# The last group of routed weights split by transfers, its four downs in three passes, the last unit's on halves of the tokens

## The chip, the cores and the metric

One Trainium2 chip, all 8 of its cores, each with the same program on its own 512 of 4096 tokens. No core talks to another. The metric is the device time in microseconds of the slowest core.

## What is computed

A layer norm without weights, and of its result `xn` two branches that are added to `x`: a linear recurrence over the 256 steps of each sequence with a complex state, and a mixture of 64 experts (hidden size 88) with 2 shared ones. Cut to what matters:

```python
xn = layernorm(x)
# recurrence: 128 complex states, h = lambda * h + B xn, out = Re(C h) + D * xn
# experts: 8 of 64 for each token, by scores of 8 groups
rw = route(xn, gate_w, gate_bias)              # weight of each expert for each token, mostly 0
expert_out = vmap(lambda g, u, d: (silu(xn @ g.T) * (xn @ u.T)) @ d.T)(Wg, Wu, Wd)
routed = einsum('eth,te->th', expert_out, rw)
out = x + recurrence(xn) + routed + mlp(xn, Sg, Su, Sd)   # 128 features
```

All experts are computed for all tokens and the weights multiply the hidden values.

## The kernel before

Features lie on the partitions, the 512 tokens of a core along the free axis. The hidden values are cut into U = 46 units of 128 rows: units 0 and 1 are the shared experts, 2 to 45 the routed ones, in 11 groups of four (group 0 is units 2 to 5, group 10, the last, units 42 to 45). A unit goes through gate and up on the tensor engine (PE), silu on ScalarE (ACT, `silu`), up times routing weight on VectorE (DVE, `up`), the product of both on DVE (`product`, in two halves of 256 tokens for the last unit: `last_product`), and down on PE (`down`), which sums over all units into PSUM `p_y`.

Precision is kept in one of two ways. "Three passes" (lines 987 to 992) split both operands into a rounded high part and a remainder, and run high x high, low weight x high, high weight x low as fp32r matmuls. All gates and ups go like that. A down either goes like that too (units in `SPLIT`) or is one matmul in full fp32 on unsplit operands (units in `FULL`: the shared ones and those of `FULL_GROUPS`, line 83, groups 0, 1 and 10); the trace records such a matmul as two.

For a unit in `SPLIT` ACT rounds the product (`hi`, line 655), behind `silu` of two units later, and the remainder comes from DVE (`unit_lo`, line 905, units in `DVE_LO`, whose product stays in the PSUM bank of their gate) or GpSimd (POOL, `lo`, line 523, units in `POOL_LO`). PE waits for it with `wait_lo`.

The weights of a group come to the chip as 768 KB and are split in one of two ways. Groups 0 to 3 and 10 are loaded raw by SP's queue; ACT rounds a block of 128x512 (`block_hi`, line 613) and POOL subtracts (`block_lo`, line 477); of groups 0, 1 and 10 only gate and up, the down staying raw. Group 10 takes the place of group 0 in `raw_w` (line 425), behind a wait for group 0's last down. Groups 4 to 9, `SUMMED_GROUPS`, are split by transfers: a DMA from POOL's queue rounds while loading (`high_part`, line 483, behind a wait for the last down of the group whose ring place it takes), ACT writes the negative (`negate`, line 632, 128x1536), and a second DMA from POOL's queue adds the weights to that (`low_part`, line 489, behind a wait for the negation).

Each engine's order is written out by hand: loops over the units with tables of what is done at which unit's slot (`SLOT_OF`, `HIGH_SLOT`, `NEGATE_SLOT`, `LOW_SLOT`, lines 287 to 290, and the steps of the recurrence). PE runs gate and up of unit u, then the downs that trail it by 5 units below unit 40 and by 4 from there (`DOWN_TRAIL`); at the end down 42, `join` (the output of the recurrence, 12 half-width matmuls, which open the two PSUM banks `p_last`), down 43 and `last_downs`, units 44 and 45 on halves of the tokens. DVE then adds `p_y` to the residual (`y_part`, line 957) and that to the two banks (line 961, two halves), and SP stores the halves.

A PSUM bank of a gate is free for the next unit when its product has been written elsewhere, or, for units in `DVE_LO`, when `unit_lo` is done (`wait_bank_free`, line 350). Unit 38 takes the gate bank of unit 34.

Of the kernel before, what the change touches and what calls it, by code (L numbers as in the profile page):

```python
# [17 lines left out]
F32 = mybir.dt.float32  # L18
F32R = mybir.dt.float32r
ALU = mybir.AluOpType  # L20
# [35 lines left out]
def build(nc, x_tok, x_feat, small, shared_down, lru_mats, routed, out):  # L56
# [5 lines left out]
    GROUPS, _, KINDS, GU, _ = routed.shape  # L62
# [7 lines left out]
    U = SC + GROUPS * GU  # L70
    W = GU * P
    BLOCKS = GROUPS * KINDS
    BANKS = 3
    RING = 6
    UP_RING = 3
    EARLY = 5
# [3 lines left out]

    HI_TRAIL = ((16, 3), (U, 2))
    DOWN_TRAIL = ((7, 7), (10, 6), (11, 5), (15, 4), (40, 5), (U, 4))
    FULL_GROUPS = (0, 1, GROUPS - 1)
    SUMMED_GROUPS = range(4, GROUPS - 1)
    W_RING = 5
    RAW_RING = 4
    HALF_T = T // 2
# [3 lines left out]
    with ctx:  # L91
# [6 lines left out]
        def sem(name):  # L98
            return ctx.enter_context(nc.semaphore(name))
# [35 lines left out]
        raw_w = sb("raw_w", [P, RAW_RING, KINDS, W])  # L135
# [26 lines left out]
        def part(k):  # L162
# [25 lines left out]
        p_last = [p_s, banks[GATE_BANK[U - 4]]]  # L188
# [39 lines left out]
        g_ready, u_ready, silu_ready, up_ready, hid_ready, hi_ready, lo_ready, y_done = (  # L228
            sem(s) for s in ("g_ready", "u_ready", "silu_ready", "up_ready", "hid_ready", "hi_ready", "lo_ready",
                             "y_done"))  # L230
        last_hid, half_done, carried_ready, part_ready, out_ready = (
            sem(s) for s in ("last_hid", "half_done", "carried_ready", "part_ready", "out_ready"))


        def half(h):
            return slice(h * HALF_T, (h + 1) * HALF_T)
# [21 lines left out]
        def group_source(i):  # L258
            return routed[i].rearrange("p k c m -> p (k c m)")
# [10 lines left out]
        def full_down(u):  # L270

            if u < SC:
                return raw_sdown[0:rows(u), u, :]
            i, c = divmod(u - SC, GU)
            return raw_block(i * KINDS + 2)[:, c * P:(c + 1) * P]

        def last_unit(i):
            return SC + GU * (i + 1) - 1
# [5 lines left out]
        FULL = [u for u in range(U) if u < SC or (u - SC) // GU in FULL_GROUPS]  # L284
        SPLIT = [u for u in range(U) if u not in FULL]
        HEAD_BLOCKS = [0, 1, 3, 4, 6, 7]
        SLOT_OF = {9: 7, 10: 8, 8: 9, 11: 10, BLOCKS - 3: U - 10, BLOCKS - 2: U - 9}
        HIGH_SLOT = {5: 4, 9: 5} | {GU * i - 12: i for i in SUMMED_GROUPS[2:]}
        NEGATE_SLOT = {11: 4} | {GU * i - 6: i for i in SUMMED_GROUPS[1:]}
        LOW_SLOT = {10: 4} | {GU * i - 7: i for i in SUMMED_GROUPS[1:]}  # L290
# [1 line left out]
        BLOCK_ORDER = HEAD_BLOCKS + LATER_BLOCKS  # L292

        DVE_LO = [u for u in SPLIT if u >= FOUR_GATES and u % 2 == 0 and u not in (28, 30)]
        POOL_LO = [u for u in SPLIT if u not in DVE_LO]

        def slot_blocks(u):
            return [b for b in LATER_BLOCKS if SLOT_OF[b] == u]
# [4 lines left out]
        def wait_block_lo(eng, b):  # L303
            if b // KINDS in SUMMED_GROUPS:
                eng.wait_ge(low_summed[b // KINDS], 16)
            elif b == 0:
                eng.wait_ge(first_lo_ready, 1)
            else:
                eng.wait_ge(w_lo_ready, BLOCK_ORDER.index(b))
# [14 lines left out]
        def wait_lo(eng, u):  # L324
            if u in DVE_LO:
                eng.wait_ge(lo_dve, DVE_LO.index(u) + 1)
            else:
                eng.wait_ge(lo_ready, POOL_LO.index(u) + 1)

        HID_ORDER = [5, 2, 6, 3, 7, 4] + list(range(8, U))  # L330

        def wait_hid(eng, u):

            if u < SC:
                eng.wait_ge(pre_ready, u + 1)
            else:
                eng.wait_ge(hid_ready, HID_ORDER.index(u) + 1)
# [49 lines left out]
        def hid_place(u):  # L387

            if u < EARLY:
                return early_silus[u][0:rows(u), :]  # L390
            return banks[GATE_BANK[u]][:, :] if u in DVE_LO else hid[:, u % RING, :]
# [12 lines left out]
        @block.sync  # L404
        def _(sp):
            for h in range(2):
                sp.dma_start(x_in[:, subs(h), :], x_tok[:, subs(h), :]).then_inc(x_loaded[h], 16)
            sp.dma_start(small_in[:, :], small).then_inc(small_loaded, 16)
            for kind in range(2):
                sp.dma_start(raw_block(kind), routed[0][:, kind].rearrange("p c m -> p (c m)")).then_inc(  # L410
                    first_loaded[kind], 16)
            sp.dma_start(raw_w[:, 1, :, :].rearrange("p k w -> p (k w)"),
                         routed[1].rearrange("p k c m -> p (k c m)")).then_inc(raw_loaded[1], 16)
            sp.dma_start(raw_sdown[:, :, :], shared_down).then_inc(sdown_loaded, 16)
            sp.dma_start(raw_block(2), routed[0][:, 2].rearrange("p c m -> p (c m)")).then_inc(first_down_loaded, 16)
            sp.dma_start(raw_lru[:, :, :], lru_mats).then_inc(lru_loaded, 16)
            for i in RAW_GROUPS[2:RAW_RING]:
                sp.dma_start(raw_w[:, i, :, :].rearrange("p k w -> p (k w)"), group_source(i)).then_inc(raw_loaded[i], 16)
            sp.dma_start(x_res[:, :], x_feat).then_inc(res_loaded, 16)


            for kind in range(2):
                wait_block_lo(sp, kind)
            sp.wait_ge(y_done, last_unit(0) + 1)
            sp.dma_start(raw_w[:, 0, :, :].rearrange("p k w -> p (k w)"), group_source(GROUPS - 1)).then_inc(
                raw_loaded[GROUPS - 1], 16)
            for h in range(2):
                sp.wait_ge(out_ready, h + 1)
                sp.dma_start(out[:, half(h)], y_out[:, half(h)]).then_inc(stored, 16)
            sp.wait_ge(stored, 32)  # L430

        @block.gpsimd
        def _(pool):
# [157 lines left out]
            def state_lo_im():  # L591
# [2 lines left out]
            between = {9: gamma, 15: clamp, 18: re_cos, 20: im_sin, 22: im_cos, 23: re_sin,  # L594
                       29: out_re_cos, 30: out_im_sin, 32: h_re, 33: out_re_sin, 34: out_im_cos, 36: h_im, 37: state_lo_re,
                       40: state_lo_im}
            for u in range(EARLY, U - GU):
                if u in LOW_SLOT:
                    low_part(LOW_SLOT[u])
                if u in HIGH_SLOT:  # L600
                    high_part(HIGH_SLOT[u])
                if u in POOL_LO:
                    lo(u)
                for b in slot_blocks(u):
                    block_lo(b)
                if u in between:
                    between[u]()

        @block.scalar
        def _(act):  # L610
# [44 lines left out]
            def hi(u):  # L655
                wait_hid(act, u)
                if u - RING in SPLIT:
                    act.wait_ge(y_done, u - RING + 1)
                act.copy(hid_parts[0][:, u % RING, :], hid_place(u)).then_inc(hi_ready, 1)  # L659

            def sine():

# [61 lines left out]
            for u in range(U):  # L724
                silu(u)
                if u < EARLY:
                    up_out(u)
                for v in trailing(u, HI_TRAIL):
                    if v in SPLIT:
                        hi(v)  # L730
                if u in DRIVE_OUT_SLOTS:
                    drive_out(DRIVE_OUT_SLOTS.index(u))
                for b in head.get(u, []) + slot_blocks(u):
                    block_hi(b)
                if u in NEGATE_SLOT:
                    negate(NEGATE_SLOT[u])
                if u == 8:
                    lru_hi()
                if u in recurrence:
                    recurrence[u]()  # L740

        @block.vector
        def _(dve):
# [72 lines left out]
            def last_product():  # L816
                u = U - 1
                wait_up(dve, u)
                dve.wait_ge(silu_ready, u + 1)
                wait_place_free(dve, u)  # L820
                for h in range(2):
                    dve.tensor_tensor(hid_place(u)[:, half(h)], banks[GATE_BANK[u]][:, half(h)],
                                      up_w[:, u % UP_RING, half(h)], ALU.mult).then_inc(last_hid, 1)
# [118 lines left out]
            for u in range(EARLY, U):  # L942
                up(u)
                for f, *k in recurrence.get(u, []):
                    f(*k)
                if u < U - 1:
                    product(u)
                if u - EARLY + SC < EARLY:
                    weighted(u - EARLY + SC)
                if u - 1 in DVE_LO:  # L950
                    unit_lo(u - 1)
            last_product()


            dve.wait_ge(carried_ready, 1)
# [9 lines left out]
        def _(pe):  # L965
# [21 lines left out]
            def three_passes(out_, hi_lo, moving, start, stop):  # L987
                w_hi, w_lo = hi_lo
                m_hi, m_lo = moving
                pe.matmul(out_, w_hi, m_hi, start=start, stop=False)  # L990
                pe.matmul(out_, w_lo, m_hi, start=False, stop=False)  # L991
                return pe.matmul(out_, w_hi, m_lo, start=False, stop=stop)  # L992
# [60 lines left out]

            def last_downs():

                wait_hid(pe, U - 2)
                for h in range(2):
                    pe.matmul(p_last[h][:, 0:HALF_T], full_down(U - 2), hid_place(U - 2)[:, half(h)], start=False,
                              stop=False)
                for h in range(2):  # L1060
                    pe.wait_ge(last_hid, h + 1)
                    pe.matmul(p_last[h][:, 0:HALF_T], full_down(U - 1), hid_place(U - 1)[:, half(h)], start=False,
                              stop=True).then_inc(half_done, 1)

            def drive(k):

# [118 lines left out]
```

## Time and profile before

| | us |
|---|---|
| time, median of 3 runs | 115.94 (115.37 to 115.99) |
| the profiled run's time | 115.37 |
| its span on the slowest core, first to last instruction | 113.6 |
| spans of the 8 cores | 113.1 to 113.6 |
| PE busy | 109.6 |
| VectorE, GpSimd, ScalarE busy | 83.8, 79.8, 69.7 |

All times below are from that run's slowest core, in microseconds from the start of its span. Matmuls are pipelined: each record lasts longer than the distance to the next, so a matmul's price is read from one start to the next. What the time has beyond the span lies before the first and behind the last instruction.

### The profile page before, as it was taken

What the parts mean: (1) busy time and instruction counts of PE and PEld (TensorE: products, weight loads), DVE (VectorE), ACT (ScalarE), POOL (GpSimd) and SP (SyncE); (2) the same over time, 40 slices, a digit from 0 to 9 for tenths busy, and PEclk for the clock granted to TensorE, in tenths of its full rate; (3) what the DMA queues carried; (4) which work ended last, traced back from release to release, by engine and by line L of the source; (5) the groups of instructions that cost most, each with busy time, mean ns of one, the idle gap of its engine ahead of it and who ended that gap; (6) DMA issues with size and microseconds to landing.
All of it is one profiled execution on the core that took longest, in us unless ns stands there. A gap on an engine that the chain in (4) does not pass through costs nothing.

```text
span 113.6 us, 1501 instructions; the slowest of 8 cores (113.1 to 113.6 us)
## 1 busy us (share of the span) xinstructions
PE 109.6 (96%) x451; PEld 81.8 (72%) x451; DVE 83.8 (74%) x173; ACT 69.7 (61%) x122; POOL 79.8 (70%) x86
## 2 busy tenths in 40 slices
PE   5999999999999999999999999999999999999990
PEld 2478788466566688878888878788887888878760
DVE  0879993999446459595885999999696696496531
ACT  4059999375254899699678676397448755633000
POOL 4427799999753497995879982479999998742000
PEclk9999999999999999999999999999999999999998
DMA  3999991002899676996998987946900000000002
GB/s 89 170 280 281 329 303 74 0 6 39 273 322 219 100 149 188 167 200 159 219 205 247 173 175 195 227 83 87 190 6 0 0 0 0 0 0 0 0 0 92
DMA packets 3895, 14.89 MB, mean 131 GB/s; under 512 B 432, under 2 KB 1200, under 8 KB 3888
## 3 DMA queue, kind: packets, MB, share of 16 engines
q0 software_dynamic: 1728, 9.44, 38.1%
q1 hardware_dynamic: 2160, 5.37, 16.5%
q8 instruction: 3, 0.05, 0.2%
q14 instruction: 4, 0.03, 0.1%
HBM read 14.54 MB, written 0.26 MB: 130 GB/s over the span
## 4 chain that ended last, share of the span: by engine, by line
PE 96%; DVE 1%; issue 0%; DVEq 0%
PE p_y L1046 9%; PE p_u L992 9%; PE p_u L990 9%; PE p_u L991 9%; PE p_g L990 8%; PE p_g L992 8%; PE p_g L991 8%; PE p_y L991 7%; PE p_y L990 7%; PE p_y L992 6%; PE p_y L970 4%; PE p_s L992 2%; PE p_s L990 2%; PE p_s L991 2%; PE p_s L1088 1%; DVE early_up L961 1%
## 5 line engine op out<-in xcount | busy, mean ns | idle before, releaser
L525 POOL TENSOR_TENSOR hid_lo<-hid,hid_hi 128x512 fp32r<-128x512 f32 x21 | 28.5, 1390 | 11.0 <-ACT hid_hi L659 11.0
L798 DVE TENSOR_TENSOR up_w<-p_u,weight_T 128x512 f32<-128x512 f32 x41 | 28.0, 682 | 10.2 <-PE p_u L992 8.5
L647 ACT ACTIVATE p_g<-p_g 128x512 f32<-128x512 f32 x34 | 19.9, 586 | 22.7 <-PE p_g L992 22.7
L990 PE MATMUL p_u<-x_hi,w_hi 128*128 128x512 f32 x43 | 17.1, 398 | 0.0
L992 PE MATMUL p_u<-x_lo,w_hi 128*128 128x512 f32 x43 | 17.1, 397 | 0.0
L991 PE MATMUL p_u<-x_hi,w_lo 128*128 128x512 f32 x43 | 17.0, 396 | 0.0
L990 PE MATMUL p_g<-x_hi,w_hi 128*128 128x512 f32 x36 | 16.5, 458 | 0.0
L813 DVE TENSOR_TENSOR hid<-p_g,up_w 128x512 f32<-128x512 f32 x22 | 15.1, 687 | 0.6
L480 POOL TENSOR_TENSOR w_lo<-raw_w,w_hi 128x512 fp32r<-128x512 f32 x11 | 14.1, 1291 | 1.2 <-ACT w_hi L617 1.2
L992 PE MATMUL p_g<-x_lo,w_hi 128*128 128x512 f32 x36 | 14.3, 396 | 0.0
L991 PE MATMUL p_g<-x_hi,w_lo 128*128 128x512 f32 x36 | 14.2, 395 | 0.0
L907 DVE TENSOR_TENSOR hid_lo<-p_g,hid_hi 128x512 fp32r<-128x512 f32 x11 | 7.6, 689 | 8.4 <-ACT hid_hi L659 8.4
L659 ACT CAST hid_hi<-hid 128x512 fp32r<-128x512 f32 x21 | 12.7, 611 | 0.9 <-DVE hid L813 0.9
L991 PE MATMUL p_y<-hid_hi,w_lo 128*128 128x512 f32 x32 | 12.7, 397 | 0.0
L990 PE MATMUL p_y<-hid_hi,w_hi 128*128 128x512 f32 x32 | 12.6, 393 | 0.0
L992 PE MATMUL p_y<-hid_lo,w_hi 128*128 128x512 f32 x32 | 12.6, 392 | 0.0
L1046 PE MATMUL p_y<-hid,raw_w 128*128 128x512 f32 x20 | 10.0, 592 | 0.0
L992 PEld LDWEIGHTS p_u<-x_lo,w_hi 128*128 128x128 f32 x43 | 8.1, 189 | 2.0
L635 ACT ACTIVATE w_lo<-w_hi 128x1536 fp32r<-128x1536 f32 x6 | 9.0, 1494 | 0.9 <-DMA w_hi<-routed 0.9
L990 PEld LDWEIGHTS p_g<-x_hi,w_hi 128*128 128x128 f32 x36 | 6.8, 188 | 3.8 <-issue 1.2
L991 PEld LDWEIGHTS p_u<-x_hi,w_lo 128*128 128x128 f32 x43 | 8.1, 188 | 1.9
L990 PEld LDWEIGHTS p_u<-x_hi,w_hi 128*128 128x128 f32 x43 | 8.1, 188 | 1.9
(180 smaller groups left out, 203.2 us busy)
## 6 DMA issues: line engine op xcount, KB each, us to landing
w_hi<-routed POOLq DMA_DIRECT2D x6, 768.0 KB, 7.0
w_lo<-routed POOLq DMA_DIRECT2D x6, 768.0 KB, 8.7
raw_w<-routed SPq DMA_DIRECT2D x4, 768.0 KB, 9.2
raw_w<-routed SPq DMA_DIRECT2D x3, 256.0 KB, 5.3
x_in<-x_tok SPq DMA_DIRECT2D x2, 128.0 KB, 2.3
raw_lru<-lru_mats SPq DMA_DIRECT2D x1, 256.0 KB, 8.6
x_res<-x_feat SPq DMA_DIRECT2D x1, 256.0 KB, 12.1
y_feat<-early_up SPq DMA_DIRECT2D x2, 128.0 KB, 1.9
```

The costliest lines, as they stand in the source:

```text
L480: pool.tensor_tensor(block_part(b, 1), raw_block(b), block_part(b, 0).bitcast(F32), ALU.subtract).then_inc(w_lo_ready, 1)
L525: pool.tensor_tensor(hid_parts[1][:, u % RING, :], hid[:, u % RING, :], hid_parts[0][:, u % RING, :].bitcast(F32), ALU.subtract).then_inc( ...
L635: act.activation(group_parts(i, 1), group_parts(i, 0).bitcast(F32), ACT.Copy, scale=-1.0).then_inc(negated, 1)
L647: act.activation(early_silus[u][0:rows(u), :] if u < EARLY else gate, gate, ACT.Silu).then_inc(silu_ready, 1)
L659: act.copy(hid_parts[0][:, u % RING, :], hid_place(u)).then_inc(hi_ready, 1)
L798: dve.tensor_tensor(up_w[:, u % UP_RING, :], banks[UP_BANK[u]][:, :], weight_T[:, :], ALU.mult).then_inc(up_ready, 1)
L813: dve.tensor_tensor(hid_place(u), banks[GATE_BANK[u]][:, :], up_w[:, u % UP_RING, :], ALU.mult).then_inc(hid_ready, 1)
L907: dve.tensor_tensor(hid_parts[1][:, u % RING, :], hid_place(u), hid_parts[0][:, u % RING, :].bitcast(F32), ALU.subtract).then_inc(lo_dve, 1)
L990: pe.matmul(out_, w_hi, m_hi, start=start, stop=False)
L991: pe.matmul(out_, w_lo, m_hi, start=False, stop=False)
L992: return pe.matmul(out_, w_hi, m_lo, start=False, stop=stop)
L1046: pe.matmul(p_y[:, :], full_down(u), hid_place(u), start=first, stop=last).then_inc(y_done, 1)
```

## The change

Group 10 moves from the raw groups to those split by transfers: `FULL_GROUPS` loses it, `SUMMED_GROUPS` gains it, and its two entries in `SLOT_OF` and SP's raw load go. By the formulas of the slot tables its high part is issued at POOL's slot 28, its negation runs at ACT's slot 34 and its low part is issued at POOL's slot 33. Its four units are in `SPLIT` now: 42 and 44 have their remainder from DVE, 43 from POOL (whose loop now runs to unit 44), and 45 is rounded by ACT and subtracted by DVE in two halves with semaphores of their own. Downs 42 and 43 become three passes of 512 tokens, downs 44 and 45 three passes for each half.

```diff
-    FULL_GROUPS = (0, 1, GROUPS - 1)
-    SUMMED_GROUPS = range(4, GROUPS - 1)
+    FULL_GROUPS = (0, 1)
+    SUMMED_GROUPS = range(4, GROUPS)
...
-        SLOT_OF = {9: 7, 10: 8, 8: 9, 11: 10, BLOCKS - 3: U - 10, BLOCKS - 2: U - 9}
+        SLOT_OF = {9: 7, 10: 8, 8: 9, 11: 10}
...
-        POOL_LO = [u for u in SPLIT if u not in DVE_LO]
+        POOL_LO = [u for u in SPLIT[:-1] if u not in DVE_LO]
...
-            for kind in range(2):
-                wait_block_lo(sp, kind)
-            sp.wait_ge(y_done, last_unit(0) + 1)
-            sp.dma_start(raw_w[:, 0, :, :].rearrange("p k w -> p (k w)"), group_source(GROUPS - 1)).then_inc(
-                raw_loaded[GROUPS - 1], 16)
...
-            for u in range(EARLY, U - GU):
+            for u in range(EARLY, U - 1):
                 if u in LOW_SLOT:
                     low_part(LOW_SLOT[u])
...
+            def last_hi():
+                u = U - 1
+                act.wait_ge(y_done, u - RING + 1)
+                for h in range(2):
+                    act.wait_ge(last_hid, h + 1)
+                    act.copy(hid_parts[0][:, u % RING, half(h)], hid_place(u)[:, half(h)]).then_inc(last_hi_ready, 1)
...
+            hi(U - 2)
+            last_hi()
...
-                if u - 1 in DVE_LO:
+                if u - 1 in DVE_LO and u < U - 1:
                     unit_lo(u - 1)
             last_product()
+            unit_lo(U - 2)
+            for h in range(2):
+                dve.wait_ge(last_hi_ready, h + 1)
+                dve.tensor_tensor(hid_parts[1][:, (U - 1) % RING, half(h)], hid_place(U - 1)[:, half(h)],
+                                  hid_parts[0][:, (U - 1) % RING, half(h)].bitcast(F32),
+                                  ALU.subtract).then_inc(last_lo_ready, 1)
...
-                wait_hid(pe, U - 2)
-                for h in range(2):
-                    pe.matmul(p_last[h][:, 0:HALF_T], full_down(U - 2), hid_place(U - 2)[:, half(h)], start=False,
-                              stop=False)
-                for h in range(2):
-                    pe.wait_ge(last_hid, h + 1)
-                    pe.matmul(p_last[h][:, 0:HALF_T], full_down(U - 1), hid_place(U - 1)[:, half(h)], start=False,
-                              stop=True).then_inc(half_done, 1)
+                for u in (U - 2, U - 1):
+                    if u == U - 2:
+                        wait_lo(pe, u)
+                    for h in range(2):
+                        if u == U - 1:
+                            pe.wait_ge(last_lo_ready, h + 1)
+                        last = three_passes(p_last[h][:, 0:HALF_T], unit_weights(u, 2),
+                                            [m[:, u % RING, half(h)] for m in hid_parts], False, u == U - 1)
+                        if u == U - 1:
+                            last.then_inc(half_done, 1)
```

## Rows read from the trace of the kernel before

**Rows 1.** The page, parts 1 and 2: busy time by engine; PE in 40 slices.
```profile
PE 109.6 (96%) x451; PEld 81.8 (72%) x451; DVE 83.8 (74%) x173; ACT 69.7 (61%) x122; POOL 79.8 (70%) x86
...
PE   5999999999999999999999999999999999999990
```

**Rows 2.** The chain that ended last, from 105 us: start, duration, what.
```profile
105.18 0.23 PE p_y L990
...
105.87 0.86 PE p_y L1046 x2
106.73 0.12 PE p_s L990
...
108.16 0.86 PE p_y L1046 x2
109.02 0.43 PE p_s L1058 x2
...
109.89 0.45 PE p_s L1062 x2
...
110.43 0.79 DVE early_up L961 x2
```

**Rows 3.** Order of time, PE's weight loads in `join`: start, duration, engine, line, operation.
```profile
107.28 0.19 PEld L991 LDWEIGHTS p_s<-state_hi,lru_w_lo 128*128 128x128 f32 x1
```

**Rows 4.** Order of time, DVE: start, duration, operation, [idle before, who ended it].
```profile
86.04 0.69 DVE L907 TENSOR_TENSOR hid_lo<-p_g,hid_hi 128x512 fp32r<-128x512 f32 x1 [0.86 <-ACT hid_hi L659]
...
99.33 0.69 DVE L907 TENSOR_TENSOR hid_lo<-p_g,hid_hi 128x512 fp32r<-128x512 f32 x1 [1.00 <-ACT hid_hi L659]
...
103.22 0.69 DVE L798 TENSOR_TENSOR up_w<-p_u,weight_T 128x512 f32<-128x512 f32 x1 [0.55 <-PE p_u L992]
...
106.04 0.76 DVE L822 TENSOR_TENSOR hid<-p_g,up_w 128x256 f32<-128x256 f32 x2
109.13 0.69 DVE L957 TENSOR_TENSOR early_up<-p_y,early_up 128x512 f32<-128x512 f32 x1 [2.34 <-PE p_y L1046]
```

**Rows 5.** Order of time, ACT: silu and the copy behind it.
```profile
80.72 0.58 ACT L647 ACTIVATE p_g<-p_g 128x512 f32<-128x512 f32 x1 [0.99 <-PE p_g L992]
81.21 0.59 ACT L659 CAST hid_hi<-p_g 128x512 fp32r<-128x512 f32 x1
...
102.41 0.58 ACT L647 ACTIVATE p_g<-p_g 128x512 f32<-128x512 f32 x1 [0.99 <-PE p_g L992]
104.51 0.58 ACT L647 ACTIVATE p_g<-p_g 128x512 f32<-128x512 f32 x1 [1.52 <-PE p_g L992]
```

**Rows 6.** Order of time, POOL: remainders, an issue, a sum of the recurrence.
```profile
74.54 1.56 POOL L525 TENSOR_TENSOR hid_lo<-hid,hid_hi 128x512 fp32r<-128x512 f32 x1 [1.86 <-ACT hid_hi L659]
76.16 0.88 POOL L492 DMA_DIRECT2D w_lo<-routed  x1
...
83.23 1.36 POOL L575 TENSOR_TENSOR lru<-lru 128x512 f32<-128x512 f32 x1
...
101.50 1.30 POOL L525 TENSOR_TENSOR hid_lo<-hid,hid_hi 128x512 fp32r<-128x512 f32 x1 [1.65 <-ACT hid_hi L659]
```

**Rows 7.** Order of time, PE: first passes of down 25, gate 38 and gate 42.
```profile
72.83 0.39 PE L990 MATMUL p_y<-hid_hi,w_hi 128*128 128x512 f32 x1
...
88.22 0.40 PE L990 MATMUL p_g<-x_hi,w_hi 128*128 128x512 f32 x1
...
97.31 0.40 PE L990 MATMUL p_g<-x_hi,w_hi 128*128 128x512 f32 x1
```

**Rows 8.** Line 487, the six `high_part` transfers, from issue to landing.
```profile
DMA to landing us min/median/max: 4.8/7.0/8.2
```

**Rows 9.** Line 635, the six negations: duration in ns, first and last start.
```profile
L635 ACT ACTIVATE w_lo<-w_hi x6: 1489/1492/1501, 33.1 to 74.4; 128x1536 fp32r<-128x1536 f32 x6
```

**Rows 10.** Line 492, the six `low_part` transfers, from issue to landing.
```profile
DMA to landing us min/median/max: 6.8/8.7/11.6
```

**Rows 11.** Stretches: bounds, length, busy PE, PEld, DVE, ACT, POOL, clock, DMA, GB/s.
```profile
68.10:72.90 4.80, 4.80 (x22) 3.75 (x21) 4.80 (x7) 2.77 (x5) 2.08 (x2) 1.00 0.87 211
```

More of the change, by code:

```diff
@@ L230, in build @@
                              "y_done"))
-        last_hid, half_done, carried_ready, part_ready, out_ready = (
-            sem(s) for s in ("last_hid", "half_done", "carried_ready", "part_ready", "out_ready"))
+        last_hid, last_hi_ready, last_lo_ready, half_done, carried_ready, part_ready, out_ready = (
+            sem(s) for s in ("last_hid", "last_hi_ready", "last_lo_ready", "half_done", "carried_ready", "part_ready", "out_ready"))
         def half(h):
```

## Prediction

> **What bounds the kernel now.** I read the page first, then the chain of work that ended last, then the four engines in order of time over the last 15 us, and at last the transfers between 65 and 97 us. The page [rows 1] says that TensorE (PE) is busy for 109.6 of 113.6 us, and its slices are full from the second to the last but one. So the span is PE's list of matmuls plus a short head and a short end; a change pays what it takes out of that list, if it brings no gap. The chain [rows 2] shows the end: three passes for down 41 (105.18), down 42 as one full-precision matmul (105.87, two records), the 12 half-width matmuls of `join` (106.73), down 43 (108.16), the four halves of downs 44 and 45 (from 109.02), and two halves of the last sum on VectorE (DVE) at 110.43. These two take 0.79 us together, one behind the other in DVE's queue, and the chain enters them through the first: so the first half of down 45 sets the end.
>
> The chain's times lie some 0.16 us behind those of the records in order of time. Where I ask below whether an operand is there in time, I take the earlier one.
>
> **PE's list, term by term.** All from [rows 2]. A full down of 512 tokens takes 0.86 us (106.73 - 105.87). Three passes of 512 take 105.87 - 105.18 = 0.69. A full half takes 0.43 (two from 109.02 to 109.89: 0.87). Passes of 256 are priced by `join`: 12 in 108.16 - 106.73 = 1.43, 0.119 each, three in 0.36.
> - downs 42 and 43: 2 x (0.86 - 0.69) = 0.34 us less;
> - down 44, two halves: 0.87 - 0.72 = 0.15 less;
> - down 45, first half: 0.43 - 0.36 = 0.07 less; the second half gains as much, but behind the first stand DVE's two sums in order (0.79, 0.40 each, more than the 0.36 by which PE's second half then follows), which stay.
> Sum: 0.56 us, if the operands are there.
>
> **Weights under the half passes.** [Rows 3]: a weight load in `join` is 0.19 us, more than the 0.119 between two of its matmuls; loads and matmuls overlap there, and the pace is the matmul's. The halves of downs 44 and 45 are the same form with as many changes of weights, so I take 0.119. The other bound is 0.19 for each pass: 6 x 0.19 = 1.14 for a unit against 0.87, which would make the two units 0.54 dearer and the whole change 0.2 us slower.
>
> The Trainium skill (TensorE: Matmul & The Clock Gate, Back-to-back issue gap) speaks against halves: it says that the spacing of matmuls in a stream of load and matmul pairs is set by both. By its figures (columns over 1.2 for a load of 128, some 107 ns, and some 109 ns for 256 columns) an estimate of both in a row is 0.22 us for a pass, and each unit would cost 1.3 us; the 0.119 of this trace says that the load is hidden here.
>
> **Are the operands there?** The new steps, from the rows of DVE [rows 4], ScalarE (ACT) [rows 5] and GpSimd (POOL) [rows 6]:
> - Low part of unit 42: `hi(42)` runs on ACT behind `silu(44)` (102.41; the copy behind an activation starts 0.49 later and takes 0.59, as at 80.72 and 81.21), 102.9 to 103.5. `unit_lo(42)` stands on DVE ahead of `up(44)` and takes the 0.69 of its like at 99.33: to 104.2. Down 42 needs it at 105.7. Cover 1.5.
> - What is queued behind that wait on DVE: `up(44)`, at 103.22 before, now at 104.2, product 44 and `up(45)`; at 0.69 each, end to end, product 44 is done at 105.6 and `up(45)` at 106.3. The two half products, 0.76 together, begin then instead of at 106.04 and end at 107.05. No PE bank waits for these, as no gate or up follows unit 45.
> - Low part of 43: `hi(43)` behind `silu(45)` (104.51), 105.0 to 105.6; POOL takes 1.30 (as at 101.50): to 106.95. Down 43 needs it at 108.16 - 0.17 (down 42 is shorter) - 0.16 = 107.83. Cover 0.9.
> - Low part of 44: `hi(44)` to 106.2, `unit_lo(44)` behind the half products, 107.05 to 107.75. Down 44 needs it at 109.02 - 0.34 - 0.16 = 108.5. Cover 0.75.
> - Unit 45 in halves: its halves of the copy on ACT stand in no row; between half of 0.59 and all of it, I take 0.4, near DVE's halves (0.76 for two). They run from 106.7, one behind the other, to 107.5; DVE's remainders follow `unit_lo(44)`: 108.15 and 108.55. PE needs the first at 109.89 - 0.34 - 0.15 - 0.16 = 109.24 and the second 0.36 later. Cover 1.0; with the price of a whole operation for each half on both engines, 108.45 and 109.15, still 0.4.
> - `y_part` (109.13 before, on DVE behind the two new halves): it waits for down 43, now 0.34 earlier, 108.8, and DVE is free at 108.55. It takes 0.69 and ends at 109.5, ahead of the first sum at 110.43 - 0.56 = 109.87.
> So the longest new wait, product to rounded half to remainder to PE, lies under join, down 43 and down 44, and costs nothing. If that cover were gone, each microsecond of it would be one of the end.
>
> **The middle: group 10 by the transfers.** What goes: two conversions of 128x512 on ACT (slots 36, 37), their two remainders on POOL, and SP's 768 KB transfer early on with its wait for `y_done`. What comes: `high_part(10)` at POOL's slot 28, `low_part(10)` at slot 33, one negation at ACT's slot 34, `lo(43)` on POOL.
> - `high_part(10)` waits for down 25. Its first pass is at 72.83 [rows 7], so with 0.69 of passes it is done at about 73.6. POOL sat idle for 1.86 us before `lo(28)` at 74.54 [rows 6]; an issue of at most the 0.88 of `low_part(9)` at 76.16 ends by about 74.5, under that. Queued behind it: `lo(28)` and `low_part(9)`; unmoved.
> - Landing: 4.8 to 8.2 us from issue, median 7.0 [rows 8]: about 81. The negation, 1.49 us [rows 9], comes on ACT behind `hi(32)` (81.21 to 81.80 [rows 5]) and ends at 83.3. The next step behind it that frees a bank is `unit_lo(34)`, 86.04 to 86.73 [rows 4], and gate 38, which takes that bank, starts at 88.22 [rows 7]: 1.5 us. The copy that `unit_lo(34)` waits for stands three ACT operations behind the negation, 83.3 + 3 x 0.5 = 84.8, and needn't start before some 85.4, so a landing must be later than about 83.9, over 10 us, to reach PE.
> - `low_part(10)` is issued when POOL is through with `h_re`, 83.23 + 1.36 = 84.6 [rows 6], and delays `lo(33)` by its 0.88; down 33 runs only behind gate and up 38 (88.22 + 1.4 = 89.6). It lands in 6.8 to 11.6 us [rows 10], 91.4 to 96.2; gate 42 asks for it at 97.31 [rows 7]. Cover at least 1.1.
> - `low_part(9)`, issued at 76.16, had the DMA engines to itself and now shares them with `high_part(10)`. Its kind takes 6.8 to 11.6, so 83.0 to 87.8. Gate 38 asks for it at 88.22. Cover 0.4 at the longest.
> I take all of it at nothing; bounds are a gain of nothing (PE has no gap there to win) and the loss of the second rival below. The removed early transfer is taken at 0: PE's slices there are full.
>
> **Rivals.**
> 1. *The end waits for the last unit's chain.* If the low half of 45 came at 109.8 or later instead of 108.15, the 0.56 would be gone and PE would merely wait instead of computing: 115.9. Against: 1.0 us of cover. For: that chain goes from DVE to ACT, back and on to PE twice, and its half-size copies stand in no row.
> 2. *Slower: the remainder of group 9 arrives late.* Place: gate 38. If `high_part(10)` and `low_part(9)` run one behind the other (82.0 for the longest high, then 6.8), gate 38 starts at 88.8, 0.6 late, which alone takes the gain; at the longest low part plus the 3.7 us that 768 KB take more, 76.16 + 15.3 = 91.5, PE loses 3.2 and the time is 118.6. It decides from a landing 12.1 us behind the issue. I price it at 117. The 3.7 us is an estimate: 768 KB at the 211 GB/s of the stretch from 68.1 to 72.9 us [rows 11].
> 3. *The half passes run at the load's 0.19:* 0.34 - 0.54 = 0.2 us slower, 116.1; with load and matmul wholly in a row, 0.31 for a pass, the two units would cost 3.7 instead of 1.74 and the time be 117.6. Against: `join` runs 12 such passes at 0.119.
> 4. *The wait for the transfers costs ACT more than a slot,* and PE with it: part of rival 2's price, and counted there.
>
> The Trainium skill (DMA: Bandwidth & Descriptors, Two DMAs through the same engine are not ordered) says that descriptors of one queue start in order; by that rule `low_part(9)` stands behind all of `high_part(10)`, which is the first price of rival 2. No row before shows this pair together.
>
> **How the numbers follow.** The profiled run took 115.37 us (span 113.6 and 1.8 around it), the fastest of three; the median is 115.94. On its own time the sum gives 114.8, on the median 115.94 - 0.56 = 115.4, which I forecast. That is 0.48%, right at the 0.5% that a measurement can tell from no change. Forecast 0.78, split evenly by which side of 0.5% it falls, since 0.56 is so near to 0.58: 0.41 faster, 0.37 within. Rival 1: 0.09 (within). Rival 3: 0.05 (within, 116.1). Rivals 2 and 4: 0.08, slower. So faster 0.41, within 0.51, slower 0.08. Range 114.8 (the sum on the fastest run) to 116.1 (rivals 1 and 3).
>
> **What would show it.** Right: p_y passes of 0.69 where 0.86 stood, half passes 0.12 apart on p_s and the other bank, PE's slices still full, the first last sum at about 109.9 in the profile. Wrong in the end part: a wait of PE for the low halves on DVE before the last passes. Wrong in the middle: a gap of PE at gate 38 or 42 with a w_lo transfer as its end, or ACT idle for w_hi for over 2 us at slot 34.

## The result, and the profile after

On chips that ran both kernels in turn, the changed kernel took 0.9942 [0.9921, 0.9964] of the time of the one before: 0.67 us less on 115.94 (0.42 to 0.92), thus 115.27 us where 115.4 was forecast. Many executions had cores at a lower granted clock or one core some 2 us longer than the rest (9 of 17 of after took over 116.5 us, the profiled one with its 116.81 among them, and 6 of 17 of before), and the ratio leaves them out: with all of them counted the medians are 116.76 after and 115.94 before. Beside the ratios the text gives spans, as medians over the core executions that were granted 0.995 of the full clock or more (before 113.4, after 112.9); for the first four experiments, whose chip granted some 0.987 on one die and 0.975 on the other, it gives the median of each die.

The page of after, parts 1 and 2 as in [rows 1]:

```profile
PE 109.0 (95%) x457; PEld 81.6 (71%) x457; DVE 87.5 (76%) x177; ACT 72.5 (63%) x126; POOL 79.7 (69%) x87
...
PE   5999999999999999999999949899999999999990
```

PE is 0.6 us less busy, with six records more. Its slices are not full around 66 to 74 us; that belongs to core 4, which the page shows, and not to the others, which took 112.2 to 113.1. From the view of the cores (span, mean granted clock):

```profile
core 3: 112.9 us, clock 0.997
core 4: 115.0 us, clock 0.996
```

Core 4 comes back in the last section. The end is read from core 3. Its chain of work that ended last, the counterpart of [rows 2] (start, duration, what):

```profile
105.77 0.23 PE p_y L999
...
106.46 0.12 PE p_s L999
...
107.89 0.23 PE p_y L999
...
108.58 0.12 PE p_s L999
...
109.30 0.12 PE p_s L999
...
109.54 0.13 PE p_s L1001
...
109.76 0.42 DVE early_up L970
```

Down 42 takes 106.46 - 105.77 = 0.69 where it took 0.86, down 43 the same, down 44's two halves 109.30 - 108.58 = 0.72 where 0.87 stood, the first half of down 45 109.67 - 109.30 = 0.37. From down 42's start to the first sum it is 3.99 us, where [rows 2] have 110.43 - 105.87 = 4.56: 0.57 less, against 0.56 forecast. The half passes follow each other at 0.12, none at 0.19.

Now the covers. DVE and ACT on core 3 in order of time (start, duration, operation, [idle before, who ended it]); they answer to [rows 4] and [rows 5]:

```profile
103.42 0.69 DVE L910 TENSOR_TENSOR hid_lo<-p_g,hid_hi 128x512 fp32r<-128x512 f32 x1 [0.86 <-ACT hid_hi L653]
104.03 0.68 DVE L801 TENSOR_TENSOR up_w<-p_u,weight_T 128x512 f32<-128x512 f32 x1
104.75 0.70 DVE L816 TENSOR_TENSOR p_g<-p_g,up_w 128x512 f32<-128x512 f32 x1
...
106.07 0.76 DVE L825 TENSOR_TENSOR hid<-p_g,up_w 128x256 f32<-128x256 f32 x2
106.75 0.68 DVE L910 TENSOR_TENSOR hid_lo<-p_g,hid_hi 128x512 fp32r<-128x512 f32 x1
107.34 0.75 DVE L959 TENSOR_TENSOR hid_lo<-hid,hid_hi 128x256 fp32r<-128x256 f32 x2
108.69 0.69 DVE L966 TENSOR_TENSOR early_up<-p_y,early_up 128x512 f32<-128x512 f32 x1 [0.60 <-PE p_y L1001]
```

```profile
81.58 1.50 ACT L629 ACTIVATE w_lo<-w_hi 128x1536 fp32r<-128x1536 f32 x1
...
106.59 0.71 ACT L660 CAST hid_hi<-hid 128x256 fp32r<-128x256 f32 x2 [0.52 <-DVE hid L825]
```

POOL on core 3, the counterpart of [rows 6]:

```profile
73.88 0.59 POOL L481 DMA_DIRECT2D w_hi<-routed  x1 [1.31 <-PE p_y L1001]
74.48 1.51 POOL L519 TENSOR_TENSOR hid_lo<-hid,hid_hi 128x512 fp32r<-128x512 f32 x1
76.05 0.88 POOL L486 DMA_DIRECT2D w_lo<-routed  x1
...
84.36 1.01 POOL L486 DMA_DIRECT2D w_lo<-routed  x1
...
105.59 1.29 POOL L519 TENSOR_TENSOR hid_lo<-hid,hid_hi 128x512 fp32r<-128x512 f32 x1 [2.90 <-ACT hid_hi L653]
```

And PE, the first passes of gate 38 and of downs 43, 44 and 45 (first half), which wait for the new operands:

```profile
88.11 0.40 PE L999 MATMUL p_g<-x_hi,w_hi 128*128 128x512 f32 x1
...
107.73 0.40 PE L999 MATMUL p_y<-hid_hi,w_hi 128*128 128x512 f32 x1
...
108.42 0.28 PE L999 MATMUL p_s<-hid_hi,w_hi 128*128 128x256 f32 x1
...
109.13 0.28 PE L999 MATMUL p_s<-hid_hi,w_hi 128*128 128x256 f32 x1
```

Cover is the time from an operand's being ready to the pass that waits for it. POOL has the low part of 43 ready at 106.88: cover 0.85. DVE has 44's at 107.43 (1.0), and the first half of 45's half way through its 0.75, at about 107.72 (1.4). None of the four passes shows idle time. The half passes have loads of the same length as those of [rows 3]:

```profile
109.14 0.19 PEld L1000 LDWEIGHTS p_s<-hid_hi,w_lo 128*128 128x128 f32 x1
```

The new `high_part(10)` and its neighbour `low_part(9)`, among the DMA issues between 72 and 78 us (the last number is the time from issue to landing):

```profile
w_hi<-routed POOLq DMA_DIRECT2D x1, 768.0 KB, 7.0
...
w_lo<-routed POOLq DMA_DIRECT2D x1, 768.0 KB, 8.5
```

`high_part(10)` lands at 80.9, before its negation starts on ACT (81.58, with no wait), and `low_part(9)` at 76.05 + 8.5 = 84.6. Gate 38 asks for it at 88.1. `low_part(10)`, issued at 84.36, takes 7.3 us and lands at 91.7; gate 42 asks for it at 97.2.

### The profile page after: what moved, and what is told of

Its sections match the earlier page's. It is cut to its first block, busy times and chain, and to the rows that moved or that the text cites. A ratio compares the mean times of both kernels' runs of the same rounds, so it can differ in the third digit from the quotient of the medians.

```text
span 115.0 us, 1520 instructions; the slowest of 8 cores (112.2 to 115.0 us)
## 1 busy us (share of the span) xinstructions
PE 109.0 (95%) x457; PEld 81.6 (71%) x457; DVE 87.5 (76%) x177; ACT 72.5 (63%) x126; POOL 79.7 (69%) x87
## 4 chain that ended last, share of the span: by engine, by line
PE 82%; DVE 6%; issue 4%; DMA 2%; POOL 1%; DVEq 0%; SPq 0%
PE p_u L1001 8%; PE p_u L999 8%; PE p_u L1000 8%; PE p_g L999 8%; PE p_y L1055 8%; PE p_g L1001 7%; PE p_g L1000 7%; PE p_y L1000 6%; PE p_y L999 6%; PE p_y L1001 6%; DMA x_in<-x_tok 2%; DVE up_w L801 2%; PE p_s L1001 2%; PE p_s L999 2%; PE p_s L1000 2%
## 5 line engine op out<-in xcount | busy, mean ns | idle before, releaser
L519 POOL TENSOR_TENSOR hid_lo<-hid,hid_hi 128x512 fp32r<-128x512 f32 x22 | 29.9, 1388 | 13.4 <-ACT hid_hi L653 13.4
L910 DVE TENSOR_TENSOR hid_lo<-p_g,hid_hi 128x512 fp32r<-128x512 f32 x13 | 8.9, 688 | 9.3 <-ACT hid_hi L653 9.3
L653 ACT CAST hid_hi<-hid 128x512 fp32r<-128x512 f32 x22 | 13.3, 610 | 1.5 <-DVE hid L816 1.5
L816 DVE TENSOR_TENSOR hid<-p_g,up_w 128x512 f32<-128x512 f32 x20 | 13.7, 687 | 0.6
L1000 PE MATMUL p_y<-hid_hi,w_lo 128*128 128x512 f32 x34 | 13.5, 397 | 0.0
L999 PE MATMUL p_y<-hid_hi,w_hi 128*128 128x512 f32 x34 | 13.4, 394 | 0.0
L1001 PE MATMUL p_y<-hid_lo,w_hi 128*128 128x512 f32 x34 | 13.3, 392 | 0.0
L474 POOL TENSOR_TENSOR w_lo<-raw_w,w_hi 128x512 fp32r<-128x512 f32 x9 | 11.5, 1294 | 1.1 <-ACT w_hi L611 1.1
L629 ACT ACTIVATE w_lo<-w_hi 128x1536 fp32r<-128x1536 f32 x7 | 10.4, 1492 | 1.3 <-DMA w_hi<-routed 1.3
L486 POOL DMA_DIRECT2D w_lo<-routed x7 | 6.6, 948 | 5.6 <-ACT w_lo L629 5.5
```

The costliest lines, as they stand in the source:

```text
L474: pool.tensor_tensor(block_part(b, 1), raw_block(b), block_part(b, 0).bitcast(F32), ALU.subtract).then_inc(w_lo_ready, 1)
L519: pool.tensor_tensor(hid_parts[1][:, u % RING, :], hid[:, u % RING, :], hid_parts[0][:, u % RING, :].bitcast(F32), ALU.subtract).then_inc( ...
L629: act.activation(group_parts(i, 1), group_parts(i, 0).bitcast(F32), ACT.Copy, scale=-1.0).then_inc(negated, 1)
L816: dve.tensor_tensor(hid_place(u), banks[GATE_BANK[u]][:, :], up_w[:, u % UP_RING, :], ALU.mult).then_inc(hid_ready, 1)
L910: dve.tensor_tensor(hid_parts[1][:, u % RING, :], hid_place(u), hid_parts[0][:, u % RING, :].bitcast(F32), ALU.subtract).then_inc(lo_dve, 1)
```

## The experiments

The theory: the gain is the price of the matmuls, three passes for one full-precision matmul, and everything else lies under cover. Rivals: the transfers bring or cost something (rival 2), and the end is set by the last unit's way from DVE to ACT, back and to PE (rival 1).

**Transfers alone, passes alone.** `e1_full_downs` is the kernel before with only the transfers of group 10 changed; downs 42 to 45 stay full:

```diff
-    SUMMED_GROUPS = range(4, GROUPS - 1)
+    SUMMED_GROUPS = range(4, GROUPS)
...
-        SLOT_OF = {9: 7, 10: 8, 8: 9, 11: 10, BLOCKS - 3: U - 10, BLOCKS - 2: U - 9}
+        SLOT_OF = {9: 7, 10: 8, 8: 9, 11: 10}
...
-            sp.dma_start(raw_w[:, 0, :, :].rearrange("p k w -> p (k w)"), group_source(GROUPS - 1)).then_inc(
+            sp.dma_start(raw_block(BLOCKS - 1), routed[GROUPS - 1][:, 2].rearrange("p c m -> p (c m)")).then_inc(
```

> Group 10's gate and up weights come by the transfers as in the change, its four downs stay full-precision matmuls on a raw block of 256 KB. Theory (PE's list of matmuls is the time, the transfers are worth nothing): the time of the kernel before, ratio 1.000 within 0.002, downs of 0.86 us in the end. Rival (part of the gain is that ACT and POOL lose four conversions and SP a transfer): 0.997 or less.

Measured: 0.9982 [0.9934, 1.0031], spans 114.6 and 115.5, both as before's on that chip. `e2_no_transfers` is the opposite: after, with group 10 split by ACT and POOL again, all three of its blocks, and SP's early transfer put back:

```diff
-    SUMMED_GROUPS = range(4, GROUPS)
+    SUMMED_GROUPS = range(4, GROUPS - 1)
...
-        SLOT_OF = {9: 7, 10: 8, 8: 9, 11: 10}
+        SLOT_OF = {9: 7, 10: 8, 8: 9, 11: 10, BLOCKS - 3: U - 10, BLOCKS - 2: U - 9, BLOCKS - 1: U - 8}
...
```

> The four downs in three passes as in the change, but group 10 is loaded raw and split by ACT and POOL, three blocks instead of two. Theory: the whole gain, ratio 0.994 to 0.996, PE without a gap in the second half. Rival (the transfers carry part of it, or the third block on POOL makes a remainder late): 0.998 or more, with PE waiting for a remainder near 95 us.

Measured: 0.9941 [0.9901, 0.9981], spans 114.1 and 115.1: 0.5 and 0.4 below before, the whole gain of the change. So the passes alone bring it, and the transfers alone bring nothing that the spans show (their ratio is known to 0.5% only). What the transfers do is to spare ACT and POOL conversions; neither sets the end.

**How near is rival 1?** The covers were read from times; this pair takes them away. Both kernels lose 10 of the 12 matmuls of `join`, and with them nearly all of the recurrence's share of the output, so that downs 43 to 45 come 1.2 us sooner:

```diff
-                for k in range(2):
-                    for h in range(2):
-                        three_passes(p_last[h][:, 0:HALF_T], [w[:, 2 + k, :] for w in lru_w],
-                                     [m[:, k, half(h)] for m in state_parts], k == 0, False)
+                for h in range(2):
+                    pe.matmul(p_last[h][:, 0:HALF_T], lru_w[0][:, 2, :], state_parts[0][:, 0, half(h)], start=True,
+                              stop=False)
```

> The kernel before with 2 instead of 12 matmuls in join (the recurrence's share of the output is left out but for one product). Theory: 10 x 0.119 = 1.19 us less, 114.4, ratio 0.990; no wait of PE before the last downs, since their operands are done at 106.8.

> The changed kernel with the same cut of join, which takes 1.19 us of cover away from the new remainders. Theory (cover 0.85 us at down 43, 1.0 at down 44, 1.4 at down 45): PE waits some 0.35 us for POOL's remainder of unit 43 and for nothing else; time 0.8 us below the changed kernel, ratio to before 0.988, and the change is worth only 0.2 us here (against the other kernel with the cut). Rival 1 (the last unit's chain from DVE to ACT and back is nearest): the wait stands before the first half of down 45. Rival 2 (the cover is larger than read): no wait, ratio 0.985.

Measured: before with the cut 113.2 and 114.4, that is 1.4 and 1.1 less than whole; after with the cut 113.3 and 114.3, only 0.8 less than `e2_no_transfers`. With the cut, the change is worth nothing (0.1 either way). PE on core 1 of `e4_cut_join_after`, and POOL:

```profile
107.66 0.28 PE L1092 MATMUL p_g<-state_hi,lru_w_hi 128*128 128x256 f32 x1
108.18 0.50 PE L999 MATMUL p_y<-hid_hi,w_hi 128*128 128x512 f32 x1 [0.24 <-POOL hid_lo L519]
108.51 0.39 PE L1000 MATMUL p_y<-hid_hi,w_lo 128*128 128x512 f32 x1
```

```profile
106.83 1.29 POOL L519 TENSOR_TENSOR hid_lo<-hid,hid_hi 128x512 fp32r<-128x512 f32 x1 [2.90 <-ACT hid_hi L653]
```

Down 43 starts 0.52 behind the last matmul of `join` instead of 0.12, and its second pass 0.33 behind the first instead of 0.23: half a microsecond, which is the change's gain. The wait is for POOL's remainder of 43, a step ahead of the last unit's chain. So rival 1 has the right kind of mechanism, but its first place is `lo(43)`, where the cover is smallest (0.85).

**Do the last unit's halves matter?** `e9_whole_last` rounds unit 45 and takes its remainder in one piece each, in place of halves:

```diff
-                for h in range(2):
-                    act.wait_ge(last_hid, h + 1)
-                    act.copy(hid_parts[0][:, u % RING, half(h)], hid_place(u)[:, half(h)]).then_inc(last_hi_ready, 1)
+                act.wait_ge(last_hid, 2)
+                act.copy(hid_parts[0][:, u % RING, :], hid_place(u)).then_inc(last_hi_ready, 2)
...
-            for h in range(2):
-                dve.wait_ge(last_hi_ready, h + 1)
-                dve.tensor_tensor(hid_parts[1][:, (U - 1) % RING, half(h)], hid_place(U - 1)[:, half(h)],
-                                  hid_parts[0][:, (U - 1) % RING, half(h)].bitcast(F32),
-                                  ALU.subtract).then_inc(last_lo_ready, 1)
+            dve.wait_ge(last_hi_ready, 2)
+            dve.tensor_tensor(hid_parts[1][:, (U - 1) % RING, :], hid_place(U - 1),
+                              hid_parts[0][:, (U - 1) % RING, :].bitcast(F32),
+                              ALU.subtract).then_inc(last_lo_ready, 2)
```

> The changed kernel with the last unit rounded and its remainder taken in one piece each, not in halves. Theory (1.4 us of cover at down 45): no change against the changed kernel, ratio to before 0.994 to 0.995, PE without a wait before the last passes. Rival (the halves are needed for the gain): 0.3 us or more above it, 0.997 or more.

Measured: span 112.8. A second timing of after on the same text beside later kernels gives the same 112.8, with its ratio at 0.9967 [0.9918, 1.0016]:

> The changed kernel once more, as the measure for the other runs on this chip: ratio to before 0.994 to 0.996.

In `e9_whole_last` (core 1, DVE) the whole remainder starts at 107.53 and ends at 108.22; down 45 needs it at 109.0. The halves buy nothing while downs 43 and 44 lie between. Rival 1 falls for this kernel.

**Rival 2, pressed.** `e5_more_transfer` gives `low_part(9)` one more competitor, 768 KB right behind `high_part(10)`, for which nobody waits:

```diff
+                if i == GROUPS - 1:
+                    pool.dma_start(raw_w[:, 0, :, :].rearrange("p k w -> p (k w)"), group_source(i)).then_inc(idle_load, 16)
```

> The changed kernel with one more load of 768 KB into an unused place, issued on POOL right behind the high part of group 10 and waited for by nobody. It adds POOL 0.6 us and shifts the low part of group 9. Theory (transfers of one queue share the engines; the low part landed 8.5 us after its issue where 12.1 is allowed): it lands some 3.5 us later, at 12, so gate 38 waits 0 to 0.5 us; time up to 0.5 us above the changed kernel, ratio to before 0.994 to 0.999. Rival (low part stands behind all of both loads): landing at 13 to 15, gate 38 waits 1 to 3 us, ratio 1.003 to 1.02. If there is more slack than read: no wait, 0.994.

Measured: span 112.9, as after, and on core 2 `low_part(9)` landed after

```profile
w_lo<-routed POOLq DMA_DIRECT2D x1, 768.0 KB, 9.3
```

(DMA issues, time to landing last), not the 12 us expected, and still 2.6 us ahead of gate 38: issued at 76.26, in at 85.6, asked for at 88.12. The 768 KB more cost 0.8 us beyond after's 8.5, which itself is 1.7 more than the 6.8 us of the same transfer in before. Rival 2 falls.

**The same price elsewhere.** If 0.17 us for a down is the whole story, group 1 (units 6 to 9), which still has full downs, should pay 4 x 0.17 = 0.7 more. Its remainders need an engine; in `e6_group1` DVE takes them (cut to what matters):

```diff
-    FULL_GROUPS = (0, 1)
+    FULL_GROUPS = (0,)
...
-        SLOT_OF = {9: 7, 10: 8, 8: 9, 11: 10}
+        SLOT_OF = {5: 5, 9: 7, 10: 8, 8: 9, 11: 10}
...
+                if u - 3 in SPLIT and u - 3 < 10:
+                    unit_lo(u - 3)
```

> The changed kernel with group 1's four downs (units 6 to 9) in three passes as well: its down block split by ACT and POOL, its units rounded on ACT, remainders on DVE, and those downs one or two units later. Theory (each full down of 512 tokens made three passes takes 0.17 us out of PE's list, wherever it stands): 0.68 us below the changed kernel, ratio to before 0.989. Rival (near 30 us the list isn't the bound: PE waits for a remainder or a bank there): no gain over the changed kernel, or slower, with PE idle between 25 and 45 us.

Measured: span 115.6, 2.7 us longer than after instead of 0.7 shorter, over 13 core executions; 9 more, granted 0.985, took 117.4. The busy time by stretches (bounds, length, PE, PEld, DVE, ACT, POOL, granted clock, DMA share, GB/s) on core 3, one of the nine:

```profile
30.40:32.50 2.10, 0.08 (x1) 0.00 (x0) 2.10 (x2) 0.52 (x1) 2.02 (x3) 1.00 0.54 85
32.50:36.40 3.90, 3.86 (x10) 3.08 (x11) 3.68 (x6) 1.23 (x2) 0.82 (x2) 0.56 0.40 156
36.40:40.00 3.60, 3.60 (x18) 2.88 (x17) 2.74 (x5) 3.26 (x6) 1.19 (x2) 1.00 0.32 38
```

PE stands still for 2.1 us while one DVE step, the first remainder of the group, lasts 4.35 us instead of 0.69. Behind that idle time the granted clock is 0.56 of full for 3.9 us, most of it at the lower level, 1.2 GHz.

Two variants ask whose fault the long step is. `e7_group1_pool` gives the remainders to POOL (the edits against `e6_group1`, without those that only take DVE's part back):

```diff
-        LOW_SLOT = {10: 4} | {GU * i - 7: i for i in SUMMED_GROUPS[1:]}
+        LOW_SLOT = {9: 4} | {GU * i - 7: i for i in SUMMED_GROUPS[1:]}
...
-        DVE_LO = [u for u in SPLIT if u < 10 or u >= FOUR_GATES and u % 2 == 0 and u not in (28, 30)]
+        DVE_LO = [u for u in SPLIT if u >= FOUR_GATES and u % 2 == 0 and u not in (28, 30)]
...
-            DRIVE_OUT_SLOTS = [11, 13]
+            DRIVE_OUT_SLOTS = [11, 14]
```

> Group 1's downs in three passes too, but with the remainders of units 6 to 9 on POOL, the low part of group 4 issued one slot earlier and the second copy out of the drive one slot later on ACT. Theory (what cost e6 its gain was one DVE step of 4.4 us behind its added remainders, and behind it the lower clock): without added work on DVE that step is 0.7 again, PE has no gap over 0.5 us near 30 us, and the time is 0.3 to 0.7 us below the changed kernel, ratio to before 0.988 to 0.992. Rival (POOL, with 4 x 1.3 + 1.3 us more, now makes the transfers of groups 4 and 5 late): PE waits at gate 18 or 22, 1 us or more, ratio 1.00 or more.

Measured: span 115.0. DVE has no long step, but POOL is late with its own, at which PE waits, here and for 0.51 us at 41.31 (core 4):

```profile
47.48 0.50 PE L999 MATMUL p_y<-hid_hi,w_hi 128*128 128x512 f32 x1 [1.40 <-POOL hid_lo L519]
```

`e8_group1_drive` is `e6_group1` with only the last of these edits, that of `DRIVE_OUT_SLOTS`:

> As e6 (remainders of units 6 to 9 on DVE), with the second copy out of the drive one slot later on ACT. Rival to the theory of e7 (the 4.2 us wait of ACT for the drive was what cost e6 its gain): then 0.3 to 0.7 us below the changed kernel. By the theory of e7 the long DVE step stays and it is 2 us slower than the changed kernel, ratio 1.01 or more.

Measured: span 114.5, the long step still there. The 1.1 us less than `e6_group1` are a second wait of PE, 1.08 us at 54.29 on core 3 there, which is gone here. DVE, then POOL, on core 2:

```profile
28.50 4.36 DVE L911 TENSOR_TENSOR hid_lo<-hid,hid_hi 128x512 fp32r<-128x512 f32 x1
```

```profile
26.71 3.78 POOL L475 TENSOR_TENSOR w_lo<-raw_w,w_hi 128x512 fp32r<-128x512 f32 x3
30.42 0.59 POOL L482 DMA_DIRECT2D w_hi<-routed  x1
31.02 1.27 POOL L475 TENSOR_TENSOR w_lo<-raw_w,w_hi 128x512 fp32r<-128x512 f32 x1
32.26 0.64 POOL L466 TENSOR_SCALAR cols<-cols 128x1 f32<-128x1 f32 x1
```

DVE's step starts during a row of POOL steps and ends at 32.86, so its own 0.69 began at about 32.2, as the last of POOL's 128x512 steps ended (32.29). Its two operands lie in SBUF, unlike those of the remainders at the end, which read the PSUM bank (p_g) and take 0.69. So the theory became: DVE is kept out by POOL's row, and a pause of POOL must cure it. `e11_group1_yields` adds to `e8_group1_drive` two waits on POOL, one for that step of DVE, one at the place of core 4's long step, and no other edit:

```diff
+                if u == 23:
+                    after(pool, rotate_sum, ROTATE_SUM, "in_re")
                 if u in POOL_LO:
                     lo(u)
+                if u == 8:
+                    pool.wait_ge(lo_dve, 1)
```

> As e8, with two waits on POOL that break its rows of steps: the third block in a row at slot 8 waits for the first remainder on DVE, and the remainder of unit 23 waits for the first sum of the recurrence on DVE. Theory (the DVE step of 4.4 us reads two SBUF operands and is kept out until POOL pauses): that step is 0.7 to 1.5 us from its start, PE's gap of 2 us behind it is gone, and the span on a core at full clock is 112.2 to 112.6 (changed kernel 112.9, e8 114.5). Rival (the step is long for another reason, its place or its operands): it stays over 4 us and the span stays at 114.5.

Measured: 0.9898 [0.9851, 0.9945] of before, span 112.1, 0.8 below after and 2.4 below `e8_group1_drive`; the wait for unit 23 alone, in the next run, is worth nothing. DVE, POOL and the stretch in which PE had its gap (core 1):

```profile
28.62 1.32 DVE L915 TENSOR_TENSOR hid_lo<-hid,hid_hi 128x512 fp32r<-128x512 f32 x1
```

```profile
26.85 2.54 POOL L475 TENSOR_TENSOR w_lo<-raw_w,w_hi 128x512 fp32r<-128x512 f32 x2
...
30.02 1.30 POOL L475 TENSOR_TENSOR w_lo<-raw_w,w_hi 128x512 fp32r<-128x512 f32 x1 [0.64 <-DVE hid_lo L915]
```

```profile
30.40:32.50 2.10, 2.10 (x10) 1.70 (x10) 2.03 (x4) 1.11 (x2) 2.08 (x3) 1.00 0.17 61
```

With POOL pausing 0.64 us the step is over in 1.32 instead of 4.36, PE has no gap, the clock stays at 2.4 GHz, and the four downs pay their price: 0.8 measured, 0.7 by the sum. This kernel is faster than both.

**Core 4 of after.** `e12_pool_yields` is after with the wait ahead of `lo(23)` alone:

```diff
+                if u == 23:
+                    after(pool, rotate_sum, ROTATE_SUM, "in_re")
```

> The changed kernel with one added wait: POOL starts the remainder of unit 23 only when the first sum of the recurrence on DVE is done. Theory (that sum, 0.7 us in most cores and 3.2 us in the profiled core of the changed kernel, is long where POOL's row of steps begins ahead of it): it is 0.7 in all cores, no core's span is 2 us over the others for that reason, and the typical span at full clock stays at 112.9. Rival (another cause): single cores with the 2.5 us more stay as frequent, about 1 in 10.

Measured: 1.0012 [0.9921, 1.0104], an interval too wide to say anything, and span 112.8 as after. The profile says more (core 4, DVE, then POOL):

```profile
62.22 0.93 DVE L927 TENSOR_TENSOR lru<-lru 128x512 f32<-128x512 f32 x1
```

```profile
63.23 1.29 POOL L519 TENSOR_TENSOR hid_lo<-hid,hid_hi 128x512 fp32r<-128x512 f32 x1 [0.64 <-DVE lru L927]
```

The step takes 0.68 to 1.05 us on all eight cores, and none of 71 core executions is over 1 us longer than the median, against 14 of 143 of after. By the spans the wait costs nothing, and no long core was seen with it; the two counts come from different chips.

## Why the prediction was right, and where a step was off

**PE's list.** Each term came out as its row said: 0.17 for downs 42 and 43 each, 0.15 for 44, 0.07 for the first half of 45; 0.57 from down 42 to the first sum. `e1_full_downs` and `e2_no_transfers` show nothing else in the gain. The ratio's 0.67 includes the 0.56 in its interval; whether the 0.1 above it is real isn't settled.

**Half passes under their loads.** Taken at `join`'s 0.119, measured 0.12; rival 3's 0.19 falls. The estimate of 0.22, which put a load and a matmul in a row, doesn't fit this trace: the passes of downs 44 and 45, each behind a load of 0.19 of its own, run 0.12 apart. The Trainium skill (TensorE: Matmul & The Clock Gate, Back-to-back issue gap) calls the two pipelined, and with that part of its rule the trace agrees.

**Covers at the end.** Forecast 0.9, 0.75 and 1.0 for units 43, 44 and 45; measured 0.85, 1.0 and 1.4. Mis-sized was DVE's pace: taken at 0.69 us for each operation, end to end, its operations start 0.59 to 0.72 apart, so `unit_lo(44)` ended at 107.43 where 107.75 was forecast, and 45's first remainder at 107.72 instead of 108.15. ACT's half copies, taken at 0.4 each, take 0.71 for two, and no remainder waited for them. None of this entered the sum, as no cover ran out, but it hid which one is next: I named the last unit's chain (rival 1), and by the forecast's own figures unit 44 was smallest, but the smallest cover is `lo(43)` on POOL, as the cut of `join` shows. When PE came 1.2 us sooner there, PE waited 0.5 (0.35 expected) and the change was worth nothing (0.2 expected).

**The middle.** Nothing gained, nothing lost, as forecast. But the term "cover 0.4 at the longest" for `low_part(9)` was far too small: it landed in 8.5 where I allowed 11.6, cover 88.1 - 84.6 = 3.5, and a whole extra transfer took 0.8 of that. The estimate of 3.7 us for 768 KB more was too large as well: `high_part(10)` added 1.7. The longest landing of six issues with other neighbours was taken for this one's bound. The Trainium skill (DMA: Bandwidth & Descriptors, Two DMAs through the same engine are not ordered) has descriptors within one queue of one DMA engine start in order. The order of landings, 80.9 and 84.6, agrees, but the low part landed 3.7 us behind the high one, where rival 2 put 6.8, and gate 38 did not wait.

**Not in the prediction** was core 4's long step, which makes the profiled run 116.81. It isn't the change's work alone: executions of before have single long cores too (4 of 269 core executions beside the experiments, 3 of 40 of after in `e10_after_again`). Whether the change makes it more frequent is open.

## What to carry to other kernels

Where the tensor engine's list is full, an edit of it is worth the difference of its matmuls' durations to within some 0.1 us, and the work is in showing that each new operand has cover; take the cover away (a cut ahead of it) to see which operand is really the next bound. Before moving an operation on two SBUF operands to DVE, look at what POOL does at that time: behind a row of POOL steps it can last six times its length, and a wait that lets POOL pause is cheap. Count a gap of PE at more than its length where the granted clock falls behind it.

## What the runs showed of the hardware

**DVE can be kept waiting through a row of POOL steps.** Core 4 of after, DVE and then POOL; under it the same DVE step on core 3:

```profile
62.71 3.17 DVE L925 TENSOR_TENSOR lru<-lru 128x512 f32<-128x512 f32 x1
```

```profile
62.67 1.40 POOL L519 TENSOR_TENSOR hid_lo<-hid,hid_hi 128x512 fp32r<-128x512 f32 x1
63.92 1.40 POOL L533 TENSOR_TENSOR lru<-lru,gnsin_t 128x512 f32<-128x512 f32 x1
65.21 0.62 POOL L481 DMA_DIRECT2D w_hi<-routed  x1
```

```profile
62.66 0.68 DVE L925 TENSOR_TENSOR lru<-lru 128x512 f32<-128x512 f32 x1
```

On core 4 DVE's step starts 0.04 us after POOL's, on core 3 ahead of it (POOL's starts at 62.88), where it takes 0.68. So 0.2 us decide over 2.5. It delays the unit behind it, and PE then waits 1.44 and 0.55 us for remainders on DVE: 2.0, the 2.1 by which this core is longer.

The Trainium skill (SBUF — State Buffer, SBUF: two separate sides) says that a pair of ports is an exclusive lock between a VectorE operation on two SBUF inputs and a GpSimd operation that reads SBUF, held for the whole instruction by whichever starts first. The runs agree on who waits for whom, but the wait was longer than one POOL operation (1.3 to 1.4): less its own 0.68, DVE's step waited 2.5 us here, through two of them, and 3.7 in `e8_group1_drive`, through the rest of a row, the DMA issue behind it and one more. In `e11_group1_yields` and `e12_pool_yields`, where POOL waits 0.64 us, at most 0.64 of it is left. What lets DVE in is not settled in every case: in `e8_group1_drive` it stayed out during POOL's DMA issue of 0.59 us, in `e11_group1_yields` the next remainder (31.18, 0.68) ran under one (31.25, 0.59).

**The clock behind a gap.** In `e6_group1` (core 3), 2.1 us without matmuls were followed by 3.9 us at a mean granted clock of 0.56. Two passes of 512 columns there:

```profile
34.50 0.63 PE L1004 MATMUL p_s<-x_lo,lru_w_hi 128*128 128x512 f32 x1
34.93 0.63 PE L1002 MATMUL p_g<-x_hi,w_hi 128*128 128x512 f32 x1
```

They start 0.43 apart instead of 0.23; the ten passes from 32.54 to 36.49 took 3.95 us instead of 2.3, so the fall cost 1.6 us on top of the gap. The spans of `e6_group1` to `e8_group1_drive` given above leave such executions out. In `e8_group1_drive` 5 core executions were granted 0.995 or more and took 114.5; 12 others were granted 0.982 to 0.985 and took 116.05, 1.6 longer (core 2 above, 116.0, is one of them). Why the clock fell in some and not in others isn't shown. Core 4's gap of 1.44 in after has no such tail (granted clock 1.00 in that stretch).
